# Attention over 128 graphs: probabilities transposed on VectorE and through device memory instead of on TensorE

## The edit

- The probabilities, normalised on GpSimd as before, are no longer transposed by TensorE. VectorE transposes them in blocks of 32x32 into `turned`; four stores write the blocks to a buffer in device memory (`moved`), and one load brings them back as `pt` with the blocks in their places.
- ScalarE makes the high part from `pt` in SBUF, GpSimd the low part (VectorE before). `pt_hi` and `pt_lo` are double now, `v_hi` and `v_lo` have five places.
- Context and projection run three slots behind the scores (one before), residual and layer norm four behind (two before); two more than that at the end: `LAST` is `GRAPHS + 5` (`GRAPHS + 2` before).
- The last step of the layer norm goes from VectorE to ScalarE, as `resid * rstd + shift`, with `shift` made on GpSimd.
- The order within the slot is another one on VectorE, ScalarE and GpSimd; on TensorE chunk 1 goes before chunk 0. The weights' high and low parts and the bias loads are spread over the first slots.

The scores stay as they were, on row tiles of 64. The core of the diff:

```diff
+V_RING = 5
-FIRST, LAST = -8, GRAPHS + 2
+FIRST, LAST = -8, GRAPHS + 5
...
+        turned = sb("turned", [TOK, 2, QUADS, HEADS * SIDE])
+        pt = sb("pt", [TOK, 2, QUADS * HEADS * SIDE])
+        pt_hi = sb("pt_hi", [TOK, 2, HEADS * TOK], F32R)
+        pt_lo = sb("pt_lo", [TOK, 2, HEADS * TOK], F32R)
+        moved = nc.dram_tensor("moved", (2, QUADS, SIDE, QUADS, HEADS * SIDE), F32, kind="Internal").ap()
...
 # sync
+                if s.has(-1):
+                    r = s.half(1)
+                    sp.wait_ge(turned_done, s.at(0))
+                    if s.after(3):
+                        sp.wait_ge(pt_loaded[r], s.turn(-3, 2))
+                    for a in range(QUADS):
+                        sp.dma_start(moved[r, :, :, a, :].rearrange("b i n -> i b n"),
+                                     turned[SIDE * a:SIDE * (a + 1), r]).then_inc(blocks_out[r], 16)
+                    sp.wait_ge(blocks_out[r], s.turn(-1, 2, 64))
+                    if s.after(3):
+                        sp.wait_ge(pt_lo_done, s.at(-2))
+                    sp.dma_start(pt[:, r, :], moved[r].rearrange("b i a n -> (b i) (a n)")).then_inc(pt_loaded[r], 16)
...
 # gpsimd
+            def pt_low(s):
+                r = s.half(0)
+                pool.wait_ge(pt_hi_done, s.at(-1))
+                nc.gpsimd.tensor_tensor(pt_lo[:, r, :].rearrange("k (h a j) -> k h a j", h=HEADS, a=QUADS),
+                                        pt[:, r, :].rearrange("k (a h j) -> k h a j", h=HEADS, a=QUADS),
+                                        pt_hi[:, r, :].bitcast(F32).rearrange("k (h a j) -> k h a j", h=HEADS, a=QUADS),
+                                        ALU.subtract).then_inc(pt_lo_done, 1)
...
             def slot(s):
...
+                if s.has(1):
+                    edges(s)
+                if s.has(4):
+                    xt_low(s)
+                if s.has(0):
+                    x_and_bias(s)
+                if s.has(-2):
+                    pt_low(s)
+                if s.has(-4):
+                    spread(s)
+                if s.has(0):
+                    normalised(s)
...
 # scalar
+            def pt_high(s):
+                r = s.half(0)
+                act.wait_ge(pt_loaded[r], s.turn(-2, 2))
+                nc.scalar.copy(pt_hi[:, r, :].rearrange("k (h a j) -> k h a j", h=HEADS, a=QUADS),
+                               pt[:, r, :].rearrange("k (a h j) -> k h a j", h=HEADS, a=QUADS)).then_inc(pt_hi_done, 1)
+            def norm(s):
+                h = s.half(0)
+                act.wait_ge(shift_made, s.at(-3))
+                if s.after(6):
+                    act.wait_ge(stored[h], s.turn(-6, 2))
+                nc.scalar.activation(normed[:, h, :], resid[:, h, :], ACT.Identity, scale=rstd[:, h:h + 1],
+                                     bias=shift[:, h:h + 1]).then_inc(normed_done, 1)
...
             def slot(s):
+                if s.has(4):
+                    xt_high(s)
+                if s.has(-2):
+                    pt_high(s)
                 if s.has(0):
                     exps(s, 0)
                 if s.qk():
+                    qk_high(s, 1)
+                    qk_high(s, 0)
+                if s.has(-3):
+                    ctx_high(s)
+                if s.qk():
+                    qk_high(s, 2)
                 if s.has(0):
                     exps(s, 1)
+                if s.has(1):
+                    v_high(s)
+                if s.has(0):
                     exps(s, 2)
+                if s.has(-4):
+                    norm(s)
...
 # vector
+            def probs_turned(s):
+                r = s.half(1)
+                dve.wait_ge(probs_done, s.at(0))
+                if s.after(3):
+                    dve.wait_ge(blocks_out[r], s.turn(-3, 2, 64))
+                nc.vector.transpose(turned[:, r], probs[:, r, :].rearrange(
+                    "q (h b j) -> q b h j", h=HEADS, b=QUADS)).then_inc(turned_done, 1)
...
             def slot(s):
+                if s.has(-4):
+                    residual(s)
+                if s.has(5):
+                    x_turned(s)
+                if s.has(0):
                     masked_max(s, 0)
                     masked_max(s, 1)
+                if s.has(-1):
+                    probs_turned(s)
+                if s.has(-4):
+                    statistics(s)
+                if s.qk():
+                    qk_low(s, 1)
+                if s.has(-4):
+                    mean_and_var(s)
+                if s.qk():
+                    qk_low(s, 0)
+                if s.has(-3):
+                    ctx_low(s)
+                if s.has(0):
                     masked_max(s, 2)
+                if s.qk():
+                    qk_low(s, 2)
                 if s.has(1):
+                    v_low(s)
+                if s.has(0):
+                    inverse_sums(s)
...
 # tensor
-            def transposed_probs(s):
-                pe.wait_ge(probs_done, s.at(0))
-                if s.after(2):
-                    pe.wait_ge(ctx_lo_done, s.at(-1))
-                for h in range(HEADS):
-                    cols = slice(h * TOK, (h + 1) * TOK)
-                    last = nc.tensor.transpose(pc_ps[:, cols], probs[:, s.half(1), cols], ident[:])
...
             def slot(s):
                 if s.has(0):
                     scores(s)
-                if s.has(-1):
-                    transposed_probs(s)
                 if s.qk():
+                    qk_products(s, 1)
                     qk_products(s, 0)
-                    qk_products(s, 1)
-                if s.has(-1):
+                if s.has(-3):
                     context(s)
                 if s.qk():
                     qk_products(s, 2)
                 if s.has(1):
                     values(s)
-                if s.has(-1):
+                if s.has(-3):
                     projection(s)
```

More of the change, by code:

```diff
@@ L80, in sem @@
             return ctx.enter_context(nc.semaphore(name))
-        stage = {w: sb(f"stage_{w}", [128, CH, HID]) for w in "qkvf"}
+        stages = {w: sb(f"stage_{w}", [128, CH, HID]) for w in "qkvf"}
+        stage = {w: stages[w][:] for w in "qkvf"}
         w_hi = {w: sb(f"w{w}_hi", [128, CH, HID], F32R) for w in "qkvf"}
@@ L176, in _, with load_weight @@
         def _(sp):
[L177 to L180, removed]
+            def load_weight(w, W):
                 for quad in range(QUADS):
@@ L195, in load_quads @@
                                  four[:, :, 96 * quad:96 * (quad + 1)]).then_inc(quads_loaded[group % 2], 16)
+            load_weight("q", Wq)
+            load_quads(0)
+            load_weight("k", Wk)
+            load_weight("v", Wv)
+            sp.dma_start(stage["f"], Wf.rearrange("(c p) n -> p c n", p=128)).then_inc(w_loaded["f"], 64)
+            load_quads(1)
             def slot(s):
-                if (s.n + 8) % LOAD == 0 and s.has(8):
+                if (s.n + 8) % LOAD == 0 and s.has(8) and s.after(0):
                     load_quads((s.n + 8) // LOAD)
[L200 to L204, removed]
+                if s.has(2):
+                    jx = (s.j + 2) % RING
+                    if s.after(2):
+                        sp.wait_ge(x_bf_done, s.at(-1))
+                    sp.dma_start(x_in[:, jx, :], x[s.at(2)]).then_inc(x_loaded[jx], 16)
                 if s.has(4):
@@ new lines, in edges, with xt_low @@
+            def edges(s):
+                ja = (s.j + 1) % RING
+                pool.wait_ge(adj_loaded[ja], s.turn(1, RING))
+                if s.after(1):
+                    pool.wait_ge(masked[CH - 1], s.at(0))
+                nc.gpsimd.tensor_scalar(edge_bias[:, s.half(1), :], adj_in[:, ja, :], -1.0, -NEG,
+                                        ALU.add, ALU.mult).then_inc(edges_done, 1)
+            def xt_low(s):
+                cols = slice(s.half(0) * TOK, (s.half(0) + 1) * TOK)
+                pool.wait_ge(xt_hi_done, s.at(5))
+                nc.gpsimd.tensor_tensor(xt_lo[:, s.parity(0), :, cols],
+                                        xt[:, s.half(0), :].rearrange("p (c t) -> p c t", c=CH),
+                                        xt_hi[:, s.parity(0), :, cols].bitcast(F32),
+                                        ALU.subtract).then_inc(xt_lo_done, 1)
@@ new lines, in x_and_bias @@
+            def x_and_bias(s):
+                pool.wait_ge(x_loaded[s.j], s.turn(0, RING))
+                if s.n == 0:
+                    pool.wait_ge(out_bias_made, 1)
+                if s.after(4):
+                    pool.wait_ge(resid_done, s.at(-3))
+                nc.gpsimd.tensor_tensor(x_bf[:, s.j, :], x_in[:, s.j, :], out_bias[:], ALU.add).then_inc(x_bf_done, 1)
+            def pt_low(s):
[5 more added lines that the diff above has]
+                                        ALU.subtract).then_inc(pt_lo_done, 1)
@@ L294, in qk_hi, with ctx_high, v_high @@
                                      bias=b_col[w][:, c:c + 1]).then_inc(qk_hi_done[i], 1)
+            def ctx_high(s):
```

(141 more changed lines are left out.)

200 lines of the change are left out of this document (68 added, 132 removed).

## The computation

```python
q, k, v = (heads(x @ W + b) for W, b in ((Wq, bq), (Wk, bk), (Wv, bv)))
scores = einsum('bhqd,bhkd->bhqk', q, k) / sqrt(64)
probs = softmax(scores + where(adj, 0.0, -9e15)[:, None], axis=-1)
ctx = einsum('bhqk,bhkd->bhqd', probs, v)      # heads put side by side again
y = x + ctx @ Wf + bf
out = (y - mean(y)) / sqrt(var(y) + 1e-5)
```

## The kernel as it stood

| | before |
|---|---|
| time, median of 3 runs | 1254.8 us |
| time of the profiled execution | 1255.05 us |
| its span | 1253.3 us |
| TensorE matmul busy | 1216.1 us (97%) |
| TensorE weight load busy | 1168.3 us (93%) |
| VectorE busy | 956.2 us (76%) |
| ScalarE busy | 815.1 us (65%) |
| GpSimd busy | 574.2 us (46%) |
| TensorE in the chain of work that ended last | 95% |
| moved by DMA | 82.02 MB |

### Its profile

One profiled execution on the slowest core, in us unless ns is written; L12 is line 12 of the kernel. 1 busy time (PEld: TensorE's weight loads), 2 busy tenths in 40 slices (PEclk: granted clock), 3 DMA queues, 4 the chain that ended last, 5 costly groups with the idle time before them and its releaser, 6 DMA issues.

```text
span 1253.3 us, 28866 instructions
## 1 busy us (share of the span) xinstructions
PE 1216.1 (97%) x9990; PEld 1168.3 (93%) x9990; DVE 956.2 (76%) x3339; ACT 815.1 (65%) x2693; POOL 574.2 (46%) x775
## 2 busy tenths in 40 slices
PE   3999999999999999999999999999999999999995
PEld 2999999999999999999999999999999999999994
DVE  3677777777777777777777777777777777777774
ACT  2666666666666666666666666666666666666662
POOL 1444444444444444444444444444444444444431
PEclk9999999999999999999999999999999999999996
DMA  8222321222221222221322221222221322221100
GB/s 165 60 66 66 79 66 41 79 66 66 79 66 41 79 66 66 79 66 41 79 66 65 79 66 41 79 66 66 79 66 40 79 66 66 79 65 42 47 20 26
DMA packets 126112, 82.02 MB, mean 65 GB/s; under 512 B 91536, under 2 KB 125968, under 8 KB 125968
## 3 DMA queue, kind: packets, MB, share of 16 engines
q1 hardware_dynamic: 125968, 80.19, 24.7%
HBM read 54.99 MB, written 25.17 MB: 64 GB/s over the span
## 4 chain that ended last, share of the span: by engine, by line
PE 95%; DVE 1%; issue 1%; POOL 1%; ACT 1%; SPq 1%; DMA 0%; POOLq 0%; ACTq 0%; DVEq 0%
PE sc_ps L453 12%; PE b_ps L439 9%; PE b_ps L437 9%; PE b_ps L438 9%; PE pc_ps L464 8%; PE o_ps L437 6%; PE o_ps L438 5%; PE o_ps L439 5%; PE a_ps L437 4%; PE pc_ps L437 4%; PE a_ps L438 4%; PE a_ps L439 4%; PE pc_ps L438 4%; PE pc_ps L439 4%; PE c_ps L439 4%; PE c_ps L437 4%
## 5 line engine op out<-in xcount | busy, mean ns | idle before, releaser
L254 POOL TENSOR_TENSOR probs<-probs,prob_inv 128x768 f32<-128x768 f32 x128 | 188.2, 1471 | 340.1 <-DVE prob_inv L414 340.1
L300 ACT CAST pt_hi<-pc_ps 128x512 fp32r<-128x512 f32 (+1 forms) x256 | 110.0, 483 | 317.0 <-PE pc_ps L464 317.0
L282 ACT ACTIVATE probs<-neg_scores,neg_max 128x128 f32<-128x128 f32 x768 | 301.2, 396 | 4.6 <-DVE neg_max L353 1.3
L353 DVE CUSTOM_DVE_ANT_0 neg_scores<-sc_ps,edge_bias 128x128 f32<-128x128 f32 x768 | 172.9, 287 | 94.2 <-PE sc_ps L453 93.7
L245 POOL TENSOR_SCALAR var_eps<-mean_var 128x1 f32<-128x1 f32 x128 | 28.3, 221 | 285.6 <-DVE mean_var L396 285.6
L409 DVE TENSOR_TENSOR ctx_lo<-pc_ps,ctx_hi 64x384 fp32r<-64x384 f32 x256 | 142.2, 555 | 21.9 <-ACT ctx_hi L316 12.9
L282 ACT ACTIVATION_READ_ACCUMULATOR probs<-neg_scores,neg_max 128x1 f32 x768 | 146.4, 191 | 0.0
L316 ACT CAST ctx_hi<-pc_ps 64x384 fp32r<-64x384 f32 x256 | 121.5, 475 | 30.9 <-PE pc_ps L439 29.4
L259 POOL TENSOR_TENSOR xt_lo<-xt,xt_hi 128x384 fp32r<-128x384 f32 x128 | 128.4, 1003 | 27.7 <-ACT xt_hi L310 27.7
L437 PE MATMUL o_ps<-wf_hi,ctx_hi 128*128 128x384 f32 x384 | 131.3, 342 | 5.0 <-DVE ctx_lo L409 5.0
L386 DVE TENSOR_TENSOR pt_lo<-pc_ps,pt_hi 128x512 fp32r<-128x512 f32 (+1 forms) x256 | 130.2, 550 | 0.9 <-ACT pt_hi L300 0.9
(11 more groups left out here) (98 smaller groups left out, 3884.9 us busy)
## 6 DMA issues: line engine op xcount, KB each, us to landing
x_quad<-in_x_dram SPq DMA_DIRECT2D x128, 192.0 KB, 3.7
x_in<-in_x_dram SPq DMA_DIRECT2D x128, 192.0 KB, 2.5
out_dram<-normed SPq DMA_DIRECT2D x128, 192.0 KB, 1.9
adj_in<-in_adj_dram SPq DMA_DIRECT2D x128, 16.0 KB, 2.2
stage_q<-in_L_gnn_Wq_dram SPq DMA_DIRECT2D x4, 144.0 KB, 2.9
stage_k<-in_L_gnn_Wk_dram SPq DMA_DIRECT2D x4, 144.0 KB, 3.6
stage_v<-in_L_gnn_Wv_dram SPq DMA_DIRECT2D x4, 144.0 KB, 4.2
stage_f<-in_L_gnn_Wf_dram SPq DMA_DIRECT2D x1, 576.0 KB
```

Of the source, the lines that this page charges most:

```text
L254: nc.gpsimd.tensor_tensor(p, p, r, ALU.mult).then_inc(probs_done, 1)
L282: last = nc.scalar.activation(probs[:, s.half(0), cols], neg_scores[:, cols], ACT.Exp, scale=-1.0, bias=neg_max[:, s.half(0), h:h + 1], ac ...
L353: last = nc.vector.tensor_tensor_reduce(out=neg_scores[:, cols], in0=sc_ps[:, at:at + TOK], in1=edge_bias[:, s.half(0), :], scale=-1.0, sc ...
```

## Forecast, written ahead of the run

The prediction took TensorE's order of work to bound the kernel in the steady state. Its terms summed as 1254.8 - 82 - 16 + 10 = 1167 us, between 1135 and 1215 us 8 times in 10.

## Timing with the edit

Change in run time: -5.8%.

The changed kernel takes 1181.56 us (median of 4 runs, 1178.33 to 1187.26) against 1254.86 us before: a ratio of 0.9422, 95% interval 0.9384 to 0.9459, 73.3 us less. The profiled execution was the longest of the four, 1187.26 us with a span of 1185.5 us.

A forecast was written before the change was run, and what follows sets the result against it.

The forecast's parts named there:

- the main term: TensorE, between scores and next product: taking out the six transposes saves 0.64 us a slot, times 128 graphs, 82 us.
- The change pays by what it takes out of TensorE's order, provided that no new wait comes back into it: Steady state: TensorE sets the pace, so the gain is what leaves its order, 0.64 us a slot or 82 us.
- One graph slot lasts 9.30 us: Steady state: slot length 9.30 us, with TensorE busy through all of it at full granted clock.
- Both have 3 us or more idle in a slot, so neither should set the pace: ScalarE gains the normalisation, GpSimd a subtraction of about 1471 ns or somewhat dearer; each has 3 us or more idle.
- Half of the wait ahead of the scores is won, 16 us: Slot start: 0.25 us waiting for VectorE's low part of q; VectorE's changed work wins half of it, 16 us.
- 10 us for two more slots of drain, a little offset by an earlier start: Kernel's end: two more slots drain at the 1.2 GHz clock level, costing 10 us, a little offset by an earlier start.
- The round trip takes 7 to 8 us and leaves about 1 us of slack in 17: Trip through memory: five issues and two landings take 7 to 8 us, leaving its two-slot loop about 1 us in 17.
- The sum: Whole kernel: 1254.8 less 82 for transposes, less 16 for half the wait, plus 10 for drain, gives 1167 us.

## Review

### Why the prediction was right

It held that the kernel would fall from 1254.8 to 1167 us; it fell to 1181.56 us. The direction and the main term were right, but its reason was only half of the cause.

- **The main cause.** TensorE's order of work was the longest thing in a slot, and the change takes six transposes, 0.64 us together, out of it. With six idle transposes put back into the changed kernel it took 1249.15 us, nearly the time before. That alone is not enough: with the transposes merely left out of the old kernel (its context then made of untransposed probabilities) it took 1257.6 us, as long as with them. The old slot had chains through other engines only just shorter than TensorE's order: from the scores over six masked maxima and the probabilities' low part on VectorE to the context; over the layer norm's trip to GpSimd to the projection; and over GpSimd's product and low part of x to the first chunk. When these were opened one after the other in the old kernel without transposes, by changing only the order on VectorE and GpSimd, the time fell to 1214.1, 1194.22 and 1173.07 us, the last 81.9 us under the kernel before. The change has an answer to all three: the low part goes to GpSimd with the context three slots behind, the layer norm's last step to ScalarE, and the low part of x ahead of the product. Its slot takes 8.75 to 8.81 us, the old one 9.36 and 9.42 us.
- **The change pays by what it takes out of TensorE's order, provided that no new wait comes back into it.** The size was right, 82 us: the old kernel gave 81.9 us once its orders were changed too, and the slots of the changed kernel gave 72.9 us. But the only wait it priced was the trip through memory. Waits that the old kernel already held, hidden behind the transposes, were not looked for. The old trace had them: the low part began at 600.54 and took 1.02 us, and the context began at 601.89, so it could hardly have begun 0.64 us earlier.
- **"One graph slot lasts 9.30 us."** That is the length of the stretch in the row; from scores to scores a slot took 9.36 and 9.42 us by turns. The sum does not use it.
- **"Both have 3 us or more idle in a slot, so neither should set the pace."** This was said of ScalarE and GpSimd, which get more work. It came out so in the changed kernel, where they work 7.00 and 6.61 of 8.81 us, but idle time is no ground for it. With the transposes left out of the old kernel VectorE was idle 90 of 400 us, and still the time did not move. The Trainium skill's Perfetto Trace Analysis, section "Identifying the Most-Contended Engine", takes the most occupied engine for the one to improve first. Here that engine was TensorE (matmuls 97%, weight loads 93% of the span), and less work on it alone, at 1257.6 us, was not enough.
- **Half of the wait ahead of the scores is won, 16 us.** The 0.25 us of idle weight loading ahead of the scores had been put down to VectorE's low part of q. This step failed: nothing was won. The 0.25 us are there in both kernels; in the changed one the last low part of k ended 1.1 us before the weight load, so no engine's work is behind them. By the nearest test they come with the change from tiles of 128 rows to tiles of 64: one full matmul put among the scores added 0.34 us to the slot, where its work is an estimated 0.06 to 0.11 us (the 256-column matmuls follow each other at 0.12 us, and six transposes of 128 columns took 0.64 us). Nor were they worth 0.25 us: the first score matmul began 0.27 us after the last projection matmul, where 0.18 us is usual, so there was about 0.09 us a slot to win. The Trainium skill's TensorEngine Tiling (Array Packing), section "Key Properties", says: "Changing tiling mode (not just tile) drains the TensorE". This case agrees in that the change costs time, the 0.34 us above; a drain itself is not seen in a trace.
- **10 us for two more slots of drain, a little offset by an earlier start.** The drain grew by 10.8 us, of which 3.1 us go with the trip through memory, and the start is 5.7 us shorter.
- **The round trip takes 7 to 8 us and leaves about 1 us of slack in 17.** It takes about 6.4 us in the steady state, and TensorE does not wait for it there. When one trip took 2.3 us more, at 148 us, the slot grew by 0.7 us, so the loop has some slack, an estimated 1 to 2 us. But the trip is not free: without it (the blocks not brought to their places) the changed kernel took 1166.84 us, 14.7 us less. In the profiled execution the larger pieces are two slots in the filling of the pipeline, 11.6 us each instead of 6.3 and 8.9, and slots 0.06 us longer behind the late trip; the sum had no term for them, and whether the other executions had the same pieces is not shown.
- **The sum.** Without the 16 us that were not to be had, it would have been 1183 us. That this is so near 1181.56 is partly luck, since the trip's cost in the slots was left out and the earlier start was given no number, and the two partly cancel.

### What to carry to other kernels

Before taking work off the engine that sets the pace, move its next waits forward by what is to be saved, and see in the timeline which operands would then be late: a well filled engine can hide a second and a third limit of nearly the same length. Here the first of them held back the whole gain, and three changes of order gave it back in pieces of 43.5, 19.9 and 21.2 us. A wait that a profile names by the last semaphore is only a wait if the producer ended just before: in the changed kernel the last low part of k ended 1.1 us before the scores' weight load, and the same 0.25 us stood there; by the nearest test it was the price of changing the tile size. And what such a gap is worth is read from the starts of the matmuls, 0.09 us here, and not from the idle weight load, 0.25 us. To show what a removed piece is worth, both runs are needed: the piece put back into the new kernel, and the piece taken out of the old one.

### What the runs showed that was not expected

- Taking 0.64 of 9.4 us out of TensorE's slot in the old kernel changed its time by +0.24% (ratio 1.0024, 1.0015 to 1.0033); three changes of order on two other engines turned that into a gain of 6.5%.
- A single full 128-column matmul between matmuls on 64-row tiles costs 0.34 to 0.40 us a slot.
- In the profiled execution of the kernel after, one late load at 148 us left the slot at 8.81 us for good; it was 8.75 us up to there, and all along in the kernel without the trip. The kernel before has the same 0.06 us in every second slot. The cause is open.
